# Graph attention and a mixture of experts: all shared slots first, results scattered into the output

### What does this kernel compute?

```python
x = x + gnn(layernorm(x), adj)     # 4096 nodes, 256 wide, 8 heads, dense 4096x4096 mask
x = x + ffn(layernorm(x))
# gnn: h = x @ W.T + b; e = leaky_relu(s_src[:,None] + s_dst[None]); masked softmax; attn @ h; elu
# ffn: top 2 of 8 experts by logits, weights = softmax of the two logits
y   = relu(x @ W1[e] + b1[e]) @ W2[e] + b2[e]        # F = 1024
out = sum_k weight_k * y_k + 0.5 * (relu(x @ Ws1 + bs1) @ Ws2 + bs2)   # one shared expert
```

### What was edited?

All 16 shared slots run before the 39 routed ones. 16 weight units (the shared expert and experts 0, 6, 7) are split in the attention half, one a head; the other 20 are loaded and split in shared slots 6 to 15, straight into their place. Whole rows (high and low part, node number, weight) are scattered into a list for each expert, once for each of the two choices; padding rows carry the number 4096. A routed slot loads its 256 rows with one plain transfer. VectorE copies their numbers and weights, forms weight times bias in the result buffer and adds weight times the product; GpSimd scatters the result into the output with an adding transfer that leaves out rows numbered 4096. The output of the shared slots is stored before.

```diff
-UNITS = 4 * (E + 1)
+GAT_EXPERTS = [E, 0, 6, 7]
+LATE_EXPERTS = [3, 4, 5, 1, 2]
+UNITS = 4 * len(GAT_EXPERTS)
+LATE_OF = {6: [0], 7: [1, 2, 3], 8: [4], 11: [5, 6, 7], 12: [8, 9, 10], 13: [11, 12, 13], 14: [14, 15, 16], 15: [17, 18, 19]}
...
 # SP queue
+        def load_slot(m):
+            r = sp.value_load(rmap[0:1, bass.ds(m, 1)], min_val=0, max_val=SPARE)
+            sp.dma_start(xs32.bitcast(I32), xs_dram[bass.ds(r * SLOT, SLOT), :].rearrange("(u p) c -> p u c", p=P)).then_inc(S["xs_in"], 16)
...
+        with sp.Fori(1, MOE_SLOTS) as m:
+            sp.wait_ge(S["t_done"], m + SH_SLOTS)
+            sp.wait_ge(S["idw_ok"], m)
+            load_slot(m)
...
 # GpSimd
+        def scatter_rows(t0, t1, k):
             for t in range(t0, t1):
+                nc.gpsimd.indirect_dma_start(out=xs_dram, out_offset=bass.IndirectOffsetOnAxis(ap=pos_i[:, k, t:t + 1], axis=0),
+                                             in_=rows32[:, t, :].bitcast(I32), in_offset=None).then_inc(S["sc_done"], 16)
...
+        pool.wait_ge(S["fin_out"], 16 * SH_SLOTS)
         for m in range(MOE_SLOTS):
+            pool.wait_ge(S["y_ok"], SH_SLOTS + m + 1)
+            if m:
+                pool.wait_ge(S["acc_done"], 16 * SUB * m)
             for u in range(SUB):
+                nc.gpsimd.indirect_dma_start(out=out_dram, out_offset=bass.IndirectOffsetOnAxis(ap=ids[:, m, u:u + 1], axis=0), in_=y_sb[:, u, :], in_offset=None,
+                                             bounds_check=N - 1, oob_is_err=False, compute_op=ALU.add).then_inc(S["acc_done"], 16)
...
 # ScalarE
+        def late_high(j):
+            k = LATE_BUF[j]
+            act.wait_ge(late_in[k], 16 * LATE_USE[j] + 16)
+            if LATE_EXPERTS[j // 4] < 3:
+                act.wait_ge(S["home_ok"], 1)
+                act.wait_ge(S["pad_out"], 16 * (E + 1))
+            nc.scalar.activation(late_unit(j)[0], late_f[k], ACT.Copy, scale=WS).then_inc(S["lhi_ok"], 1)
...
 # VectorE
+        def late_low(j):
+            dve.wait_ge(S["lhi_ok"], j + 1)
+            hi, lo = late_unit(j)
+            nc.vector.scalar_tensor_tensor(out=lo, in0=late_f[LATE_BUF[j]], scalar=WS, in1=hi, op0=ALU.mult, op1=ALU.subtract).then_inc(S["llo_ok"], 1)
...
+        def row_fields(m):
+
+            dve.wait_ge(S["xs_in"], m * 16 + 16)
+            settle(dve)
+            nc.vector.tensor_copy(ids[:, bass.ds(m, 1), :].rearrange("p o u -> p (o u)"), xs32[:, :, D:D + 1].rearrange("p u o -> p (u o)"))
+            nc.vector.tensor_copy(row_wts[:, bass.ds(m * SUB, SUB)], xs32[:, :, D + 1:D + 2].rearrange("p u o -> p (u o)")).then_inc(S["idw_ok"], 1)
+
+        def routed_slot(s, e, more, first=False):
+            m = s - SH_SLOTS
             for k in range(4):
                 split_hidden(s, k, True)
+            dve.wait_ge(S["idw_ok"], m + 1)
             if not first:
+                dve.wait_ge(S["acc_done"], m * 16 * SUB)
+            settle(dve)
+            for u in range(SUB):
+                b2 = b2_sb[:, :, :].rearrange("p e d -> p (e d)")[:, bass.ds(e * D, D)]
+                last = nc.vector.tensor_scalar(y_sb[:, u, :], b2, row_wts[:, bass.ds(m * SUB + u, 1)], XS * WS, ALU.mult, ALU.mult)
+            last.then_inc(S["bw_ok"], 1)
+            dve.wait_ge(S["bw_ok"], m + 1)
             dve.wait_ge(S["y_ps"], s + 1)
             settle(dve)
             for u in range(SUB):
+                last = nc.vector.scalar_tensor_tensor(out=y_sb[:, u, :], in0=ps_y[:, u * D:(u + 1) * D], scalar=row_wts[:, bass.ds(m * SUB + u, 1)], in1=y_sb[:, u, :], op0=ALU.mult, op1=ALU.add)
             last.then_inc(S["y_ok"], 1)
+            if more:
+                row_fields(m + 1)
```

More of the change, by code:

```diff
@@ L51 @@
 SH_SLOTS = N // SLOT
-SH_A = SH_SLOTS * 5 // 8
-SH_X = 8
 MOE_SLOTS = (K * N - E) // SLOT + E
 SLOTS = SH_SLOTS + MOE_SLOTS
-SH_B = SH_A + MOE_SLOTS
-CAP = N
-ROW_SLOTS = E * CAP // SLOT
+CAP = N + SLOT
+SPARE = E * CAP // SLOT
+XTRA = 128
+RW = 2 * D + 4
 TA = 20
 LG = 4
+LATE_OF = {6: [0], 7: [1, 2, 3], 8: [4], 11: [5, 6, 7], 12: [8, 9, 10], 13: [11, 12, 13], 14: [14, 15, 16], 15: [17, 18, 19]}
+LATE_BUF = [0, 1, 2, 0, 1, 3, 2, 0, 1, 3, 2, 0, 1, 3, 2, 0, 1, 3, 2, 0]
+LATE_USE = [LATE_BUF[:j].count(k) for j, k in enumerate(LATE_BUF)]
+LATE_SLOT = {j: n for n, js in LATE_OF.items() for j in js}
 RSQRT_SEED = 1597463007.0
@@ L236, in layer @@
     adj_in = [sem(f"adj_in{k}") for k in range(STAGE)]
-    g_in = [sem(f"g_in{k}") for k in range(4)]
+    late_in = [sem(f"late_in{k}") for k in range(4)]
     adj_v = adj_t.rearrange("b (n k) p i -> b n p k i", k=2)
@@ L249, in units_of, with late_unit @@
     def units_of(g):
[L251 to L254, removed]
+        return [(g - H, 5)] if H <= g < 3 * H else []
+    def late_unit(j):
+        e = LATE_EXPERTS[j // 4]
+        a = home(e) + j % 4 * 2 * F
+        return w_flat[:, a:a + F], w_flat[:, a + F:a + 2 * F]
+    late_f = [hext[:, 4 * k:4 * k + 4, :].rearrange("p t c -> p (t c)")[:, 0:F] for k in range(4)]
     def settle(eng):
@@ L309, in load_unit, with pad_rows, load_late @@
         def load_unit(u):
[L310 to L323, removed]
-        def load_expert(e, done):
-            sp.dma_start(w_sb[:, e, :].rearrange("p (u c) -> p u c", u=4), w16_dram[4 * e:4 * e + 4].rearrange("u p l c -> p u (l c)")).then_inc(S[done], 16)
+            sp.dma_start(wf[u % WB], w_all[4 * GAT_EXPERTS[u // 4] + u % 4]).then_inc(wf_in[u % WB], 16)
+        def load_expert(e, done):
+            i = GAT_EXPERTS.index(e)
+            sp.dma_start(w_flat[:, home(e):home(e) + EW].rearrange("p (u c) -> p u c", u=4), w16_dram[4 * i:4 * i + 4].rearrange("u p l c -> p u (l c)")).then_inc(S[done], 16)
+        def pad_rows(row):
+            sp.dma_start(xs_dram[bass.ds(row, SLOT), :].rearrange("(u p) c -> p u c", p=P),
+                         pad32.bitcast(I32).rearrange("p (o c) -> p o c", o=1).broadcast_to([P, SUB, RW // 2])).then_inc(S["pad_out"], 16)
+        def load_late(j):
+            k = LATE_BUF[j]
+            if LATE_USE[j]:
+                before = max(i for i in range(j) if LATE_BUF[i] == k)
+                sp.wait_ge(S["llo_ok"], before + 1)
+            sp.dma_start(late_f[k], w_all[4 * LATE_EXPERTS[j // 4] + j % 4]).then_inc(late_in[k], 16)
         for b in range(NB):
@@ L389, in _ @@
[L389 to L417, removed]
@@ new lines, in _ @@
+        first_use = {LATE_BUF.index(k): k for k in range(4)}
+        for s in range(SH_SLOTS):
+            if s == 4:
+                sp.wait_ge(S["hp3_ok"], 2)
+                load_expert(0, "w0_in")
+            if s == 10:
+                sp.wait_ge(S["pos_ok"], 2)
+                for e in range(E):
+                    pad_rows(sp.value_load(pad_at[0:1, e:e + 1], min_val=0, max_val=E * CAP - SLOT))
+            if s == 13:
+                sp.wait_ge(S["sc_done"], 16 * 2 * NT)
+                sp.wait_ge(S["t_done"], 9)
+                load_expert(6, "w6_in")
+            if s == 14:
+                sp.wait_ge(S["pad_out"], 16 * (E + 1))
+                sp.wait_ge(S["map_ok"], 1)
+                load_slot(0)
+            if s == 15:
+                sp.wait_ge(S["t_done"], SH_SLOTS)
+                load_expert(7, "w7_in")
+            if s:
+                sp.wait_ge(S["fin_out"], 16 * s)
+            for j, k in first_use.items():
+                if s == max(2 * k + 2, LATE_SLOT[j] - 1):
+                    load_late(j)
+            sp.wait_ge(S["y_ok"], s + 1)
+            sp.dma_start(out_dram[s * SLOT:(s + 1) * SLOT, :].rearrange("(u p) d -> p u d", p=P), x2[:, s * SUB:(s + 1) * SUB, :]).then_inc(S["fin_out"], 16)
+            for j in range(len(LATE_BUF)):
+                if LATE_USE[j] and max(LATE_SLOT[i] for i in range(j) if LATE_BUF[i] == LATE_BUF[j]) == s:
+                    load_late(j)
@@ L560, in ranks, with transposes @@
             nc.tensor.matmul(ps_g[:, 2 * T * E:3 * T * E], ones2, v, start=False, stop=True, skip_group_check=True).then_inc(S["rank_ps"], 1)
-        def transposes(s, static=True):
-            rows = xhl[:, s * SUB:(s + 1) * SUB, :, :] if static and s < SH_X else xs
-            if rows is xs:
-                if static:
-                    pe.wait_ge(S["xs_in"], 16 * (s - SH_X + 1 if s < SH_A else s - SH_B + 1 + SH_A - SH_X))
-                else:
-                    pe.wait_ge(S["xg_in"], (s - SH_A + 1) * 32)
+        def transposes(s):
+            early = isinstance(s, int) and s < SH_SLOTS
+            rows = rows16[:, s * SUB:(s + 1) * SUB, :] if early else xs
+            if not early:
+                pe.wait_ge(S["xs_in"], (s - SH_SLOTS) * 16 + 16)
             for l in range(2):
@@ L573, in transposes @@
                         o = (l * DC + c) * SLOT + u * P
-                        last = nc.tensor.transpose(ps_t[0][:, o:o + P], rows[:, u, l, c * P:(c + 1) * P], ident16[:, :])
+                        last = nc.tensor.transpose(ps_t[0][:, o:o + P], rows[:, u, l * D + c * P:l * D + (c + 1) * P], ident16[:, :])
```

(159 more changed lines are left out.)

374 lines of the change are left out of this document (126 added, 248 removed).

### Where does the old version spend its time?

The page is one execution under the profiler, slowest core; times in us unless marked ns, Lnnn a source line. Parts: engine busy times, 40 slices in busy tenths (PEclk is TensorE's granted clock), DMA queues, the critical chain, the costliest instruction groups (busy, mean ns, idle before and its releaser), DMA issues.

```text
span 1685.7 us, 54646 instructions
## 1 busy us (share of the span) xinstructions
PE 1446.4 (86%) x22674; PEld 1345.1 (80%) x22675; DVE 1199.5 (71%) x2066; ACT 1077.8 (64%) x1373; POOL 210.3 (12%) x223
## 2 busy tenths in 40 slices
PE   6769999997988888989999779523999999999994
PEld 5569899997988888889999658422888888888883
DVE  4799999998999989989988745402444444444476
ACT  0189999998989989899998535301334443333431
POOL 0000000000000000000000260500111111111176
PEclk9979999999999999999999989857999999999997
DMA  9765545666667565732320544761111111111254
GB/s 283 260 231 209 208 169 203 239 228 244 215 244 251 203 243 205 278 128 96 112 99 28 188 15 128 64 100 13 50 44 50 48 46 50 50 50 44 63 159 148
DMA packets 109814, 239.57 MB, mean 142 GB/s; under 512 B 35777, under 2 KB 64706, under 8 KB 104642
## 3 DMA queue, kind: packets, MB, share of 16 engines
q1 hardware_dynamic: 100224, 218.09, 40.1%
q0 software_dynamic: 8864, 18.66, 4.5%
q10 hardware_dynamic: 546, 0.13, 0.0%
HBM read 190.15 MB, written 46.69 MB: 141 GB/s over the span
## 4 chain that ended last, share of the span: by engine, by line
PE 35%; ACT 25%; DVE 13%; DMA 10%; issue 9%; POOL 5%; SPq 3%; DVEq 0%; POOLq 0%; ACTq 0%
ACT w_sb L777 22%; PE acc L600 14%; PE acc L585 13%; DMA w_sb<-adj_t 5%; PE acc L616 4%; POOL w_sb L476 4%; DVE w_sb L977 2%; PE acc L618 2%; DVE w_sb L1204 2%; DMA id_dram<-idt,pos_i 2%; DMA w_sb<-w_all 2%; POOL id_dram L450 1%; DVE w_sb L963 1%; PE aux L574 1%; SPq L400 1%
## 5 line engine op out<-in xcount | busy, mean ns | idle before, releaser
L616 PE MATMUL acc<-w_sb 128*128 128x132 f16 x8192 | 749.3, 224 | 89.1 <-DVE w_sb L1204 70.2
L616 PEld LDWEIGHTS acc<-w_sb 128*128 128x128 fp8e4 x8192 | 733.3, 99 | 98.9 <-DVE w_sb L1204 77.2
L618 PE MATMUL acc<-w_sb 128*128 128x66 f16 x8192 | 746.2, 195 | 2.2 <-issue 2.0
L777 ACT ACTIVATE w_sb<-w_sb,d_cur 128x1024 fp8e4<-128x1024 f32 x704 | 738.7, 1140 | 0.1
L618 PEld LDWEIGHTS acc<-w_sb 128*128 128x128 fp8e4 x8192 | 729.8, 99 | 3.7 <-issue 3.7
L729 ACT ACTIVATE hf<-acc,b_sb 128x256 f32<-128x256 f32 x440 | 185.3, 475 | 379.5 <-PE acc L585 346.2
L600 PE MATMUL acc<-w_sb,hh 128*128 (+1 forms) x2640 | 314.5, 281 | 28.5 <-DVE hh L1273 25.1
L1204 DVE TENSOR_TENSOR w_sb<-w_sb 128x1024 uint32<-128x1024 uint32 x256 | 311.8, 1218 | 33.9 <-ACT w_sb L777 32.9
L600 PEld LDWEIGHTS acc<-w_sb,hh 128*128 128x128 f16 x2640 | 261.9, 100 | 68.9 <-issue 17.2
L585 PE MATMUL acc<-xt,w_sb 128*128 128x256 f16 x2640 | 300.6, 274 | 2.8 <-issue 2.6
L585 PEld LDWEIGHTS acc<-xt,w_sb 128*128 (+1 forms) x2640 | 258.2, 98 | 36.1 <-issue 4.9
(11 more groups left out here) (186 smaller groups left out, 753.2 us busy)
## 6 DMA issues: line engine op xcount, KB each, us to landing
w_sb<-adj_t SPq DMA_DIRECT2D x64, 1024.0 KB, 10.2
w_sb<-v_dram SPq DMA_DIRECT2D x30, 1056.0 KB, 4.8
w_sb<-w_all SPq DMA_DIRECT2D x36, 512.0 KB, 4.5
w_dram<-w_sb SPq DMA_DIRECT2D x36, 512.0 KB, 3.0
w_sb<-w_dram SPq DMA_DIRECT2D x9, 2048.0 KB, 17.7
w_sb<-s_dram SPq DMA_DIRECT2D x32, 512.0 KB, 6.5
ys_dram<-y_hd SPq DMA_DIRECT2D x39, 256.0 KB, 2.1
v_dram<-w_sb SPq DMA_DIRECT2D x8, 1056.0 KB, 4.3
```

Of the source, the lines that this page charges most:

```text
L616: nc.tensor.matmul(acc_tile(q, it, 0, VW), m_ring[:, slot, it * P:(it + 1) * P], v_cur[:, q, j, :], start=(j == 0 and it % 3 == 0), stop=F ...
L618: last = nc.tensor.matmul(acc_tile(q, it, 2 * VC, VW), mask[b % 2][:, j, it * P:(it + 1) * P], v_cur[:, q, j, 2 * VC:VW], start=False, sto ...
L777: nc.scalar.activation(m_ring[:, j % (RING * GJ), :], s_cur[:, q, :], ACT.Relu, bias=d_cur[:, q, 1, j:j + 1], scale=STEP, saturate=False). ...
```

### How fast was the old version?

| | us |
|---|---|
| median of 3 runs (lowest, highest) | 1679.59 (1677.16, 1681.47) |
| the profiled execution, and its span | 1687.52, 1685.7 |
| first to last start of the attention matmuls of L616 | 91.2, 925.6 |
| first to last start of the first products L585 | 926.3, 1655.9 |
| TensorE busy, VectorE, ScalarE, GpSimd | 1446.4, 1199.5, 1077.8, 210.3 |
| TensorE busy in 1090 to 1120 us, and in 1150 to 1180 us | 0.00, 1.62 |
| TensorE busy in 1180 to 1590 us | 410.00 |
| TensorE busy in 1660 to 1686 us | 6.98 |

### What happened to the run time?

Faster: a run takes 10.4% less time than it did.

The changed kernel takes 1504.71 us (median of 4 runs, 1502.67 to 1505.16) against 1679.22 us: a ratio of 0.8958, 95% interval 0.8943 to 0.8974. The profiled execution has a span of 1502.6 us against 1685.7 us, 183.1 us less.

| stage | before | after | change |
|---|---|---|---|
| first products of the experts start at | 926.3 us | 876.4 us | -49.9 |
| shared slots ahead: time over 10.93 us a slot | 98.6 (10 slots, 926.31 to 1134.21) | 13.8 (16 slots, 876.41 to 1065.11) | -84.8 |
| 39 routed slots: time over 10.93 us a slot | 30.1 (1134.21 to 1590.56) | 1.8 (1065.11 to 1492.75; the last has no transposes, 0.44 us) | -28.3 |
| behind them | 29.6 over six shared slots | 9.9 | -19.7 |

The account below looks back on a forecast made before the run. The prediction took TensorE to bound both halves: 926 - 20 + 601 + 25 + 15 + 18 + 8 = 1573 us of span, less 7 us for a timed run, gives 1565 us, range 1530 to 1608 us.

Parts of the forecast that it names:

- The 7 us taken off for a timed run: Whole kernel: a timed run was to take 7 us less than the summed span of 1573 us, so 1565 us.
- The attention half: 20 us forecast: Attention half: sixteen heads with 20 units fewer should give back some 20 us.
- The shared slots: 25 + 15 us forecast: Shared slots: 25 us for closing the attention, 15 us for 20 splits beside 10 MB of loads and row scatters.
- The routed slots: 18 us forecast: Routed slots: load chain of 5.6 us against transposes at 5.24 us, some 0.45 us in each of 38 slots.
- The scattered addition hides: Routed slots: adding results into the output by scatter should hide, costing 8 us only after the last slot.
- The end, 8 us forecast: After the last slot: the final scattered addition was to cost 8 us.
- The way to the slow side: Single result buffer: if two scatters land in 12 us, not 5, 39 slots grow over 3 us each; about 1690 us; slower 0.04.

### Why was the prediction right in direction and wrong in size?

The forecast was 1565 us, with 1530 to 1608 us as the range; 1504.7 us came. In the expert half the mechanisms were the right ones and two terms were mis-sized; in the attention half the engine that sets the pace was named wrongly. All three errors went to the slow side: 29.9 us in the attention half, 26.2 us in the shared slots, 16.2 us in the routed slots, together 72 us; the end, 1.9 us longer than forecast, goes the other way, and the span was 1502.6 us where the sum says 1573 us. The 7 us taken off for a timed run did not come either: the median lies 2.1 us above the span.

**The main cause.** The expert half became 133 us shorter, the attention half 50 us. In the expert half TensorE before stood still for 72.7 us because the rows of the first routed slots were late: number scatters landed 30 us after their issue, and 39 lists of numbers were read one by one, in 58.8 us. Behind the routed slots 64 gathers on GpSimd, from 1594.7 us on, set the end. Now 16 shared slots cover the making of the lists, a slot is one plain load, and the output grows by adding scatters inside the slots: the wait for rows is 1.6 us, and the span ends 9.9 us behind the last product. The order of slots does not do this alone: with it changed alone (number lists and final gathers kept, expert loads spread) the kernel took 1693.3 us, 1.0053 of the time before. The waits for rows fell to 23.7 us and the routed slots lost nothing, but 94 us lay behind the last product. In the changed kernel, where the scattered addition stands in place of those gathers, it is 9.9 us. What the addition would give without the new order, no run shows.

**The attention half: 20 us forecast, 49.9 us measured.** This step failed most. I took TensorE to bound this half, compared a head where units are split (27.1 us) with one of the last block (25.1 us), and took 20 of 36 parts of the difference. ScalarE paces this half: from 300 to 700 us of the changed kernel it is busy for 400 us of 400, TensorE for 381. ScalarE's rows before had the price: 36 splits of 1.044 us, and 26.6 us of idle time ahead of them for loads that came late. With 16 units the splits take 16.9 us and the idle time is 0; both differences and 3.1 us of waits for VectorE add up to 50.4 us. With all 36 units put back into the changed kernel it became 47.2 us longer. So the cost is no share in proportion to the units: with one unit a head all of the idle time is gone, and a head takes 24.1 us, 3 us less in each of 16. The comparison was off as well: the stretch that gave 25.1 us began behind the last late split, and from 20 us later on it gives 24.3 us. Why one unit a head leaves no wait at all was not tested.

**The shared slots: 25 + 15 us forecast, 13.8 us measured.** Before, ten slots lost 98.6 us, of which 44.3 us are the wait for rows and some 54 us the closing of the attention block, routing and a mean granted clock of 0.91 (926 to 1076 us). I put that down as 40 us. The changed kernel loses 13.8 us in 16 slots, with the clock at 1.00 and the 20 late splits among them; TensorE's waits for VectorE in these slots fell from 23.0 to 7.2 us. The order is the smaller part of the reason: with the order alone changed and the second round of number scatters left out, no slot waited for its rows, and 16 shared slots still lost 42.4 us. That the changed kernel does the closing in smaller steps between slots is read from the trace; that this is the rest of the reason was not tested. I allowed for late loads from the bytes that would move; none came to matter.

**The routed slots: 18 us forecast, 1.8 us measured.** The chain was named rightly (result read, fields, register, load, transposes), but each link was taken long: 0.4 us for the fields (0.15 us behind the result), 1.1 us for the register (0.88 us), 2.9 us for the load (2.7 us). 4.93 us came where 5.6 us was forecast, against transposes at 5.24 us. The multiplication was off too: 5.6 less 5.24 is 0.36 us, 14 us over 38 slots, not 0.45 and 18. A chain that misses by 0.4 us costs 38 slots; one that fits by 0.3 us costs nothing. A forecast this near to the edge should have been given both outcomes instead of the middle of one.

**Row scatters against number scatters: not in the forecast.** The forecast gave the list's form no price but its reading. With all shared slots first, leaving out the second round of number scatters took the kernel from 1.0053 to 0.9890 of the time before, some 27 us: a 22.9 us wait for a slot load was gone. The numbers' own packets took only 9.2% of the transfer engines' time; a packet of the plain loads beside them took 0.72 us, against 0.11 us without them. The changed kernel scatters 64 times as well, but rows of 1032 bytes, and beside these a plain packet took 0.10 us. That is in line with the Trainium skill, "DMA: Bandwidth & Descriptors", section "Specifications", which names 512 B as the least transfer for line rate and says that below it the engine reads, modifies and writes. That this is what happens to the numbers here, no trace shows; nor was the size changed by itself.

**Right.** The scattered addition hides: it lands 3.9 us after its issue, and VectorE waited for it 12.1 us in 39 slots without TensorE waiting for VectorE in any routed slot. The end, 8 us forecast, is 9.9 us. The way to the slow side, 12 us to land, did not come.

### What carries over to other kernels?

Find the engine that paces a stage and read its work and its idle time, row by row: here ScalarE's rows held the whole 50 us, where a comparison of two stretches gave 20. Do not scale a wait by the number of transfers: 16 units of 36 left none of it. Work moved ahead of a wait pays only if nothing then follows the last product: reordering alone won 58 us ahead of it and lost 64 us behind. Price a list by what its scatters do to the transfers beside it: number scatters of 4 bytes, with next to no bytes of their own, made plain packets take 6.5 times as long.

### What did the runs show of the hardware that was not expected?

- Scatters of 4-byte numbers from GpSimd slow other transfers far beyond their own share: in the kernel with the new order alone, from 1056 to 1090 us, they took 9.2% of the transfer engines' time, and plain transfers moved 1.90 MB in 95.6% of it; with the scatters left out, 4.51 MB in 37.5%. In the kernel before, three 2 MB loads issued together while the second round ran landed after 51.9 us (median), against a median of 17.7 us over all nine.
- An adding scatter of 128 rows of 1 KB occupies GpSimd for 1.57 us (78 of them, 122.7 us) against 1.10 us for a plain scatter of 128 rows of 1032 bytes; it lands 3.9 us after its issue.
- Small instructions on ScalarE are not cheap in proportion: splits of 8 columns instead of 1024 cut 36 splits from 37.6 to 20.7 us on ScalarE, so the 20 small ones took some 0.2 us each (20.7 less 16 of 1.044, over 20).
